# A fused attention-like and FFN layer on eight cores: stages run pass by pass, finer waits, a new order

**Profiler page.** The page is one execution under the profiler, slowest core; times in us unless marked ns, Lnnn a source line. Parts: engine busy times, 40 slices in busy tenths (PEclk is TensorE's granted clock), DMA queues, the critical chain, the costliest instruction groups (busy, mean ns, idle before and its releaser), DMA issues.

```text
span 85.9 us, 1761 instructions; the slowest of 8 cores (85.0 to 85.9 us)
## 1 busy us (share of the span) xinstructions
PE 77.5 (90%) x610; PEld 60.3 (70%) x610; DVE 63.7 (74%) x117; ACT 54.2 (63%) x130; POOL 52.4 (61%) x88
## 2 busy tenths in 40 slices
PE   4999899999799899999999999999999999999400
PEld 1352366575379687979879888899878988989200
DVE  1062835999999999999999999943497668477830
ACT  4282699999898977842395752579606795570310
POOL 5114298998687998653399395896757318105910
PEclk9999999999999999999999999999999999999999
DMA  1978996009200660059000000001100011000044
GB/s 8 266 164 220 369 345 210 5 6 136 45 8 0 81 106 4 0 48 143 0 0 0 0 8 0 0 0 55 67 8 0 0 57 65 0 8 0 0 159 85
DMA packets 5464, 5.74 MB, mean 67 GB/s; under 512 B 336, under 2 KB 4944, under 8 KB 5456
## 3 DMA queue, kind: packets, MB, share of 16 engines
q1 hardware_dynamic: 3840, 4.06, 16.8%
q0 software_dynamic: 1328, 1.18, 10.1%
q10 hardware_dynamic: 288, 0.39, 1.3%
HBM read 5.77 MB, written 1.05 MB: 79 GB/s over the span
## 4 chain that ended last, share of the span: by engine, by line
PE 57%; DVE 14%; DMA 8%; POOL 7%; issue 5%; SPq 2%; ACT 1%; POOLq 1%; DVEq 0%
PE ps L419 12%; PE ps L416 12%; DMA xT_in<-x_t 8%; PE ps L446 8%; DVE rec L925 4%; PE ps L333 4%; PE ps L305 3%; PE ps L306 3%; PE ps L309 3%; PE ps L355 2%; PE ps L361 2%; PE ps L356 2%; DVE cum_kv L920 2%; DVE cum_w L911 1%; POOL h_l L1206 1%
## 5 line engine op out<-in xcount | busy, mean ns | idle before, releaser
L1206 POOL TENSOR_TENSOR h_l<-h,h_h 128x512 f16<-128x512 f32 x9 | 10.4, 1162 | 9.2 <-ACT h_h L737 9.1
L925 DVE RECIPROCAL rec<-cum_w 128x256 f32<-128x256 f32 x8 | 13.9, 1735 | 0.0
L976 DVE SCALAR_TENSOR_TENSOR h<-ps,h 128x512 f32<-128x512 f32 x12 | 8.1, 671 | 5.4 <-PE ps L419 3.3
L733 ACT ACTIVATE h<-ps 128x512 f32<-128x512 f32 x12 | 7.1, 593 | 7.2 <-PE ps L419 7.1
L419 PE MATMUL ps<-x1T_l,up_w 128*128 128x256 f16 x48 | 9.2, 273 | 0.0
L416 PE MATMUL ps<-x1T_h,gate_w 128*128 128x256 f16 x48 | 9.2, 273 | 0.0
L416 PE MATMUL ps<-x1T_h,up_w 128*128 128x256 f16 x48 | 9.2, 273 | 0.0
L419 PE MATMUL ps<-x1T_l,gate_w 128*128 128x256 f16 x48 | 9.2, 273 | 0.0
L737 ACT CAST h_h<-h 128x512 f16<-128x512 f32 x12 | 7.3, 616 | 2.2 <-DVE h L976 2.1
L355 PE MATMUL ps<-y_h,swi_hi 128*128 128x256 f16 x32 | 7.6, 272 | 0.9 <-DVE swi_lo L875 0.8
L1194 POOL TENSOR_TENSOR y<-y,rec 128x256 f32<-128x256 f32 x8 | 5.8, 726 | 3.9 <-DVE rec L925 2.1
(11 more groups left out here) (125 smaller groups left out, 225.6 us busy)
## 6 DMA issues: line engine op xcount, KB each, us to landing
xT_in<-x_t SPq DMA_DIRECT2D x3, 256.0 KB, 7.5
x_in<-x SPq DMA_DIRECT2D x3, 256.0 KB, 7.4
out<-s SPq DMA_DIRECT2D x3, 256.0 KB, 2.3
qkv_st<-w_qkv_t SPq DMA_DIRECT2D x2, 256.0 KB, 6.3
swi_st<-w_swiglu_t SPq DMA_DIRECT2D x1, 512.0 KB, 7.9
gate_w<-w_gate_t POOLq DMA_DIRECT2D x1, 384.0 KB, 6.0
up_w<-w_up_t POOLq DMA_DIRECT2D x1, 384.0 KB, 5.6
down_w<-w_down_t POOLq DMA_DIRECT2D x1, 384.0 KB, 6.2
```

The lines of the kernel that those rows point to most:

```text
L733: nc.scalar.activation(h[:, k % HB], halves(GATE_BANKS[k]), ACT.Silu, scale=DEQ).then_inc(silgate_ready, 1)
L925: nc.vector.reciprocal(rec[:, g, c, :], cum_w[:, g, c, :]).then_inc(rec_ready, 1)
L976: nc.vector.scalar_tensor_tensor(h[:, k % HB], halves(UP_BANKS[k]), DEQ, h[:, k % HB], ALU.mult, ALU.mult).then_inc(h_ready, 1)
L1206: nc.gpsimd.tensor_sub(h_l[:, k], h[:, k % HB], h_h[:, k]).then_inc(h_lo_pool, 1)
```

**Timings so far.**

| what | value |
|---|---|
| time, median of 3 runs | 88.49 us (88.47 to 88.69) |
| the profiled execution's own time | 87.73 us |
| its span (slowest core) | 85.9 us |
| PE busy | 77.5 us, 90% |
| DVE (VectorE) busy | 63.7 us, 74% |
| ACT (ScalarE) busy | 54.2 us, 63% |
| POOL (GpSimd) busy | 52.4 us, 61% |
| granted TensorE clock | 1.00 in every 5 us stretch up to 80 us, 0.97 in the last 6 us |

**Reference program.**

```python
# x: (8, 1024, 256); w_qkv (768, 256), w_swiglu (512, 256), w_out (256, 256); FFN hidden width 768
q, k, v = split(einsum('btd,ed->bte', rms_norm(x), w_qkv))
q, k = rms_norm(q), rms_norm(k)
w = exp(k)
y = sigmoid(q) * cumsum(w * v, axis=1) / (cumsum(w, axis=1) + 1e-6)
u, g = split(einsum('bte,fe->btf', y, w_swiglu))
attn = x + einsum('btd,ed->bte', u * silu(g), w_out)
x1 = layernorm(x + attn)
gate, up = x1 @ (w_gate / 127).T, x1 @ (w_up / 127).T      # integer weights
out = layernorm(x1 + (silu(gate) * up) @ (w_down / 127).T)
```

**Patch.** It runs stages b, c, d and v one pass at a time over all parts of a PSUM bank, each pass behind its own wait, and splits stages b and c into calls for their high and low passes, so that others can stand between them. The scaling of the q/k weights to the high part is done half by ScalarE (q columns) and half by VectorE (k columns). The swiglu weights' high and low parts are made in two halves, gate columns first. Transpositions wait for one tile at a time, and the first layer norm announces each tile. The last FFN block is computed in two halves (pieces 11 and 12). The order of stages on all four engines and the PSUM bank tables are new. The bank tables and most of the new orders are left out here.

```diff
+QK_HI_PARTS = (2, 2)
+K = slice(D, 2 * D)
+Q = slice(0, D)
+SWI = (slice(D, 2 * D), slice(0, D))
+H_LO_POOL = [0, 1, 2, 3, 4, 5, 6, 8, 10, 12, 11]
+H_LO_DVE = [7, 9]
...
+        def piece(q):
+
+            if q < LAST_K:
+                return q, slice(0, 2)
+            return LAST_K, slice(q - LAST_K, q - LAST_K + 1)
+
...
-            def first_qk(t, c):
+            def first_qk_high(t, c):
 
                 dst = ps[:, QK_BANKS[t], :]
                 pe.wait_ge(first_xT_hi, t + 1)
-                pe.wait_ge(qk_hi_done[c], 1)
+                pe.wait_ge(qk_hi_done[c], QK_HI_PARTS[c])
                 mm(dst, xT_h[:, c, tile_rows(t)], qkv_hi[:, c, QK], start=(c == 0), stop=False)
                 pe.wait_ge(first_xT_lo, t + 1)
                 mm(dst, xT_l[:, c, tile_rows(t)], qkv_hi[:, c, QK], start=False, stop=False)
+
+            def first_qk_low(t, c):
+
+                dst = ps[:, QK_BANKS[t], :]
                 pe.wait_ge(qk_lo_done[c], 1)
                 last = mm(dst, xT_h[:, c, tile_rows(t)], qkv_lo[:, c, QK], start=False, stop=(c == KC - 1))
                 if c == KC - 1:
@@ -298,138 +314,153 @@
                 n = g * TT + t
...
+            def v_pass(g, x_part, w_part, opens=False, closes=False):
+                for t in range(TT):
+                    for c in range(KC):
+                        last = mm(halves(V_BANKS[g])[:, t, :], x_part[:, c, tile_rows(g * TT + t)], w_part[:, c, V],
+                                  start=(opens and t == 0 and c == 0), stop=(closes and c == KC - 1),
+                                  skip_group_check=True)
+                return last
+
             def stage_v(g):
 
+                if g == 0:
+                    pe.wait_ge(first_xT_hi, TT)
+                else:
+                    pe.wait_ge(xT_hi[g], 1)
+                pe.wait_ge(v_hi_done, 1)
+                v_pass(g, xT_h, qkv_hi, opens=True)
                 if g == 0:
                     pe.wait_ge(first_xT_lo, TT)
-                    pe.wait_ge(v_hi_done, 1)
-                    pe.wait_ge(v_lo_done, 1)
                 else:
-                    pe.wait_ge(xT_hi[g], 1)
                     pe.wait_ge(xT_lo[g], 1)
+                v_pass(g, xT_l, qkv_hi)
+                pe.wait_ge(v_lo_done, 1)
+                v_pass(g, xT_h, qkv_lo, closes=True).then_inc(v_filled, 1)
...
+            def b_pass(bank, first_col, g, y_part, w_part, opens=False, closes=False):
+                for j in range(2):
+                    cols = slice(first_col + j * P, first_col + (j + 1) * P)
+                    for c in range(KC):
+                        last = mm(halves(bank)[:, j, :], w_part[:, c, cols], y_part[:, g, c, :],
+                                  start=(opens and j == 0 and c == 0), stop=(closes and c == KC - 1),
+                                  skip_group_check=True)
...
+            def stage_b_gate_high(g):
+
...
+                pe.wait_ge(swi_hi_done, 1)
+                b_pass(G_BANKS[g], D, g, y_h, swi_hi, opens=True)
+                pe.wait_ge(swi_lo_done, 1)
+                b_pass(G_BANKS[g], D, g, y_h, swi_lo)
+
+            def stage_b_gate_low(g):
 
                 pe.wait_ge(y_lo, g + 1)
-                b_low(G_BANKS[g], D, 0, g)
...
+            def last_part_e(t, q):
+
+                k, part = piece(q)
+                i, rows_t, w = part.start, slice(t * P, (t + 1) * P), down_w[:, 2 * (k % JP) + part.start, :]
+                pe.wait_ge(h_hi, q + 1)
+                mm(f_tile(LAST, t), h_h[:, k, i, rows_t], w, start=False, stop=False, skip_group_check=True)
+                wait_h_lo(pe, q)
+                return mm(f_tile(LAST, t), h_l[:, k, i, rows_t], w, start=False, stop=(q == PIECES - 1),
+                          skip_group_check=True)
...
-            keep_warm(5, 7)
+            keep_warm(6, 7)
             first_xT_part(0)
-            keep_warm(5, 1)
+            keep_warm(6, 1)
             first_xT_part(1)
-            keep_warm(5, 2)
-            first_qk(0, 0)
-            first_qk(1, 0)
-            first_qk(0, 1)
-            first_qk(1, 1)
+            keep_warm(6, 1)
+            first_qk_high(0, 0)
+            first_qk_high(1, 0)
+            first_qk_low(0, 0)
+            first_qk_low(1, 0)
+            first_qk_high(0, 1)
+            first_qk_high(1, 1)
+            first_qk_low(0, 1)
+            first_qk_low(1, 1)
+            stage_v(0)
             stage_qk(1, 0)
-            stage_v(0)
             stage_qk(1, 1)
             stage_t_w(0)
-            stage_t_kv(0)
             pe.wait_ge(ssqk_ready, 1)
             pe.wait_ge(tq_ready, 1)
+            stage_t_kv(0)
             stage_qk(2, 0)
+            stage_v(1)
+            pe.wait_ge(cumw_done, 2)
...
             stage_qk(3, 1)
+            stage_v(2)
+            pe.wait_ge(cumw_done, 4)
+            stage_b_gate_high(0)
+            pe.wait_ge(kv_ready, 4)
             stage_t_kv(1)
-            pe.wait_ge(cumw_done, 2)
-            stage_b_first(0)
-            stage_b_gate(0)
-            stage_b_up(0)
+            stage_b_up_high(0)
+            stage_b_gate_low(0)
...
-            stage_d_gate(10)
+            stage_e_high(7)
             stage_e_low(6)
-            pe.wait_ge(h_ready, 10)
             stage_d_up(10)
-            stage_d_gate(11)
-            pe.wait_ge(silgate_ready, 10)
+            stage_e_high(8)
+            pe.wait_ge(silgate_ready, 11)
             stage_d_up(11)
-            stage_e_high(7)
+            stage_e_low(7)
+            pe.wait_ge(silgate_ready, 12)
+            stage_d_up(12)
             stage_e_low(8)
-            stage_e_high(8)
-            stage_e_low(7)
-            pe.wait_ge(silgate_ready, 11)
+            pe.wait_ge(silgate_ready, 13)
             stage_e_high(9)
+            stage_e_high(10)
+            stage_e_low(10)
             stage_e_low(9)
+            last_part_e(0, LAST_K)
+            last_stage_e(0)
+            last_part_e(1, LAST_K)
             last_residual2(1)
-            last_stage_e(0)
             last_stage_e(1)
...
             def qk_hi_part(c):
                 act.wait_ge(w_in[f"qk{c}"], 16)
-                nc.scalar.mul(qkv_hi[:, c, QK], qkv_st[:, c, QK], WS).then_inc(qk_hi_done[c], 1)
-
-            def swi_hi_part():
+                nc.scalar.mul(qkv_hi[:, c, Q], qkv_st[:, c, Q], WS).then_inc(qk_hi_done[c], 1)
+
+            def swi_hi_part(j):
                 act.wait_ge(w_in["swi"], 16)
...
+            def qk_hi_part(c):
+                dve.wait_ge(w_in[f"qk{c}"], 16)
+                nc.vector.tensor_scalar_mul(qkv_hi[:, c, QK], qkv_st[:, c, QK], WS).then_inc(qk_hi_done[c], 1)
+
+            def qk_hi_part(c):
+                dve.wait_ge(w_in[f"qk{c}"], 16)
+                nc.vector.tensor_scalar_mul(qkv_hi[:, c, K], qkv_st[:, c, K], WS).then_inc(qk_hi_done[c], 1)
+
             def qk_lo_part(c):
-                dve.wait_ge(qk_hi_done[c], 1)
+                dve.wait_ge(qk_hi_done[c], QK_HI_PARTS[c])
...
+            def swi_lo_part(j):
+                dve.wait_ge(swi_hi_done, j + 1)
+                nc.vector.scalar_tensor_tensor(swi_lo[:, :, SWI[j]], swi_st[:, :, SWI[j]], WS, swi_hi[:, :, SWI[j]],
+                                               ALU.mult, ALU.subtract).then_inc(swi_lo_done, 1)
...
+            qk_hi_part(0)
             qk_lo_part(0)
             first_xT_lo_part(0)
             first_xT_lo_part(1)
+            qk_hi_part(1)
             qk_lo_part(1)
             v_hi_part()
+            v_lo_part()
             xT_hi_part(1)
             xT_lo_part(1)
-            v_lo_part()
             kv_tile(0)
             kv_tile(1)
```

More of the change, by code:

```diff
@@ L25 @@
 NK = NG * JP
+PIECES = NK + 1
+LAST_K = NK - 1
 QKV = 3 * D
@@ L35 @@
 LAST = NG - 1
[L39 to L58, removed]
+XT_BANKS = (7, 2)
+QK_BANKS = (5, 0, 3, 4, 1, 6, 5, 4)
+V_BANKS = (6, 2, 3, 1)
+W_BANKS = (7, 7, 7, 2)
+KV_BANKS = (5, 2, 3, 0)
+TQ_BANKS = (7, 2, 6, 5)
+G_BANKS = (7, 0, 4, 1)
+U_BANKS = (0, 2, 3, 4)
+O_BANKS = (2, 1, 0, 4)
+X1_BANKS = (4, 1, 3, 6)
+GATE_BANKS = (3, 4, 3, 6, 4, 2, 6, 3, 0, 1, 3, 2, 7)
+UP_BANKS = (7, 6, 1, 7, 5, 0, 4, 5, 2, 5, 6, 3, 2)
+F_BANKS = (2, 7, 4)
+LAST_F_BANKS = (0, 7)
+F_CLOSED_HIGH, F_CLOSED_LOW = (), (2, 5, 8)
+QK_HI_PARTS = (2, 2)
[4 more added lines that the diff above has]
+H_LO_DVE = [7, 9]
 def post_ln_layer_kernel(nc, x, x_t, w_qkv_t, w_swiglu_t, w_out_t, w_gate_t, w_up_t, w_down_t, out):
@@ L300, in stage_qk @@
                 pe.wait_ge(xT_hi[g], 1)
-                if g == 1:
-                    for c in range(KC):
-                        pe.wait_ge(qk_lo_done[c], 1)
                 for c in range(KC):
+                    pe.wait_ge(qk_hi_done[c], QK_HI_PARTS[c])
                     mm(dst, xT_h[:, c, tile_rows(n)], qkv_hi[:, c, QK], start=(c == 0), stop=False)
+                for c in range(KC):
+                    pe.wait_ge(qk_lo_done[c], 1)
                     mm(dst, xT_h[:, c, tile_rows(n)], qkv_lo[:, c, QK], start=False, stop=False)
```

(181 more changed lines are left out.)

280 lines of the change are left out of this document (122 added, 158 removed).

**Effect.** The edit saved 1.4% of the run time.

The changed kernel took 87.45 us in the median of four runs (86.72, 87.27, 87.63 and 97.83 us), the kernel before 88.48 us beside it. Without that run the changed kernel's median is 87.27 us; the ratio is 0.986, with a 95% interval of 0.983 to 0.990, about 1.2 us faster.

The account below looks back on a forecast made before the run. TensorE was taken to hold the kernel between 10.12 and 80.4 us. Start, middle, worse order and end summed as 88.5 - 1.0 - 1.1 + 0.2 + 0.2 = 86.8 us, range 85.3 to 88.4.

Parts of the forecast that it names:

- The start: Before the first scans: v moved ahead and shared q/k weight scaling bring group 1 and everything behind about 1.0 us earlier.
- The middle: TensorE's waits on low parts: halved weights and separated passes take 1.1 us, of which 0.2 us is given back.
- The hole in front of the first swiglu product: TensorE idles 0.8 us there on the low part of the swiglu weights; most of it should go.
- small holes: Issue holes around the other low parts, similar to the 0.3 us wait for a low part of p; most should go.
- The cost of the new order: VectorE is full from 15 to 50 us, so where order is worse 0.2 us of the gains is given back.
- The halves of the swiglu weights: Halved weights, together with passes with other stages between high and low, should take 1.1 us of TensorE's idle time.
- The end: Tail behind TensorE: the first of the last two tiles hangs on the last half block too, adding 0.2 us.
- The strongest way to a slower kernel: Inside the FFN TensorE waits two or three times for GpSimd's 1.16 us h parts, tail grows: 89.2 us; slower 0.13.
- the distance of the two tiles: In the tail, the last two tiles finish about 0.65 us apart, not 0.9, with VectorE and GpSimd finishing both in turn.

**Why the forecast of a gain was right, and two of its steps were not.**

The change made the kernel 1.2 us faster (88.48 to 87.27 us, ratio 0.986). The main cause is that the swiglu stage and above all the output projection no longer stop in their middle for the low part that GpSimd is still making: TensorE does other products between the high passes and the low one. With those two stages put back into their old form, and every other part of the change kept, the mean span of cores at full clock rose from 84.02 to 85.72 us; the kernel before stood at 85.66 us on the same chip. The old form alone gives back the whole gain. The trace of that kernel has TensorE's weight loads waiting 2.1 us for low parts of p, the changed kernel's 0.3 us. It is the products in between that count. The middle stretch, from the first transposition of w to the last down product, was 65.37 us on cores at full clock in the changed kernel and 66.98 us with the old form; with the passes kept, but each low pass put right behind its high ones, it was 67.18 us.

The forecast was 86.8 us, a gain of 1.7 us, made up of 1.0 us at the start, 1.1 us in the middle less 0.2 us lost to the new order, and less 0.2 us at the end. Its range, 85.3 to 88.4 us, held the time.

- **The start, forecast 1.0 us earlier: wrong.** This is the step that made the sum too large. The first transposition of w came 0.22 us earlier in the mean of the cores (13.77 to 13.55 us). In the median of the cores the first q/k products ended at 9.26 us in place of 9.37 us, 0.11 us sooner where the forecast said 0.5 us. With the old start put back, the changed kernel had its transposition 0.7 us later in the median (14.04 us against 13.30 us) and still took 0.987 of before, so little of an earlier start reached the end. The same start in the kernel before gave 1.003 (1.000 to 1.007); there the v products, moved ahead, waited up to 1.3 us for the low part of their weights. The forecast read one core and took its gap for the kernel's. The latest core of the changed kernel's profile, at 15.13 us, is late for another reason: its TensorE ran at half rate until 10.37 us. A core with the old start came as late, at 15.14 us, in the kernel before with its low swiglu weights made earlier.
- **The middle, forecast 0.9 us net: the size was about right, the reason only in part, so the close match is partly luck.** It measured 0.79 us. What the matmuls start later than their steady spacing (0.11 us for 256 columns, 0.22 us for 512) can be added up from the timelines, in the mean of the eight cores. The hole in front of the first swiglu product, which the forecast priced at 0.8 us, went from 1.06 to 0.02 us, and the holes in front of low parts of y and p, which it counted at 0.3 us and "small holes", from 1.08 to 0.37 us. But 0.96 us came back: 0.40 us on a scan, 0.25 us in front of products with h_l, 0.31 us in small holes. The two closings are not worth the same. A hole of 1.06 us made again in front of the swiglu products, by moving v products behind that stage, cost 0.3 us of the stretch and nothing that shows in the time (0.983 of before), and making those low weights earlier in the kernel before moved the hole to another wait and cost 0.5 us of the mean span. VectorE is full there (5.00 us of every 5 between 15 and 40 us before), which fits a hole that changes its place. With the two stages in their old form, though, the holes in front of low parts of y and p grew from 0.4 to 2.1 us on cores at full clock, and the stretch from 65.37 to 66.98 us.
- **The cost of the new order, forecast 0.2 us: too small.** The new order with the old form has a middle stretch of 66.98 us where the kernel before has 66.25 us. The new order pays only together with the new form; the new form in the old order was not run, so what it would give alone stays open.
- **The halves of the swiglu weights**, which the forecast named with that wait, are a smaller part: with the weights made whole and late, five of eight cores kept their middle stretch, three lost 0.8 us of it, and the mean span of cores at full clock was 84.80 us. The changed kernel had 84.42 us on another chip, and two variants with the halves 84.26 and 84.61 us on the same one, so the share is 0.2 to 0.5 us and not settled more closely.
- **The end, forecast 0.2 us longer: right**, up to the last store's issue (2.33 to 2.55 us behind the last down product). The first of the last two tiles now waits for the last half block as well: its residual begins 0.35 us ahead of the last down product in place of 0.57 us, and so VectorE reaches the second one later. The last two stores are issued 0.66 us apart in both kernels, so the distance of the two tiles, of which the forecast also spoke, had no part in it.
- **The strongest way to a slower kernel that the forecast named**, TensorE waiting inside the FFN for parts of h that GpSimd makes, did not come about: in the changed kernel only one gap of 0.20 us stands before a product with h_l, near the end.

What stays open is the end behind the last store's issue. It took 3.20 to 3.44 us in the mean in three profiles with the old tail and 2.73 to 3.06 us in five with the new one. The store of group 2, issued 0.99 us before the last in place of 0.55 us, may be why; held back again, it gave 3.10 us, between the two, and the changed kernel on another chip had 3.22 us on its four cores at full clock. It also stays open how much the earlier start is worth in the changed kernel, between nothing and some tenths of a us.

**What to carry to other kernels.**

When an operand is split in parts that different engines make one after the other, put other products between the pass that needs the first part and the pass that needs the late one: here that was worth 1.6 us of 84, and the same stage order without it lost everything. Running a stage pass by pass over the whole bank makes room for that, but gains nothing if the late pass follows at once. Before counting an idle stretch of one engine as time to be won, see whether another engine is full there; if it is, most of the stretch may move, not go. And read a start on all cores: one core can be a microsecond or more later than the others in one execution.

**What the runs showed of the hardware that was not expected.**

- The rate of TensorE at the start and the clock on the page do not agree. On core 1 of the changed kernel 512-column matmuls start 0.43 us apart until 10.37 us and 0.22 us apart behind it, while the granted clock reads 1.00 in each of the first three 5 us stretches. By their spacing these are the lower and the higher of TensorE's two levels, 1.2 and 2.4 GHz. TensorE had been idle for 0.91 us before 5.26 us on that core; core 5 waited until 5.51 us for its x and was at the higher rate at once. By the Trainium skill, page "TensorE: Matmul & The Clock Gate", section "Wait — 56ns, not 53.3ns?", 512-column matmuls start 426.7 ns apart at the lower level and 215.7 ns at the higher; the trace agrees. The same page of the Trainium skill, section "Seeing it yourself", warns that clock events in a trace can be unreliable; that agrees with the 1.00 beside matmuls at half rate.
- The eight cores do the same work, but the first transposition of w lay between 12.90 and 15.13 us in one execution. The stretch behind it was 65.37 to 65.62 us on all of them: nearly all scatter is in the start and in the last stores. The latest core was the one at half rate the longest, until 10.37 us; in the kernel with the swiglu weights made whole it was again such a core, at half rate until 9.70 us and with that transposition at 14.68 us, where the other seven had it between 13.01 and 13.61 us.
- The time from the last store's issue to the end often goes by pairs of cores: in the changed kernel's profile 2.3 us on cores 0 and 1, and 3.2 to 3.4 us on the others; with the store of group 2 held back 3.5 and 3.8 us on cores 0 and 1, and 2.7 us on cores 4 to 7. It is not always so: in the kernel before, cores 6 and 7 took 3.16 and 3.65 us.
